# Reordering two engines in a recurrent stage, and splitting the first norms and loads of a four-layer kernel

## Chip, cores and metric

One core of a Trainium2 chip. The metric is the device time of one execution in microseconds (us); the core runs TensorE (PE, its weight loads PEld), VectorE (DVE), ScalarE (ACT), GpSimd (POOL) and SyncE (SP, which issues the DMAs here).

## The reference

2048 tokens (8 sequences of 256, width 128) go through four layers, each as `x = x + layernorm(layer(layernorm(x)))`: grouped attention, a 16-expert feed-forward layer, a recurrent layer of four steps, and an 8-expert layer. Cut to the parts that the change touches:

```python
def _L0_attn_ref(X, Wq, Wk, Wv, Wpost):
    Q = (X @ Wq).reshape(n, s, NUM_GROUPS, HEADS_PER_GROUP, KEY_WIDTH)
    K = (X @ Wk).reshape(n, s, NUM_GROUPS, KEY_WIDTH)
    V = (X @ Wv).reshape(n, s, NUM_GROUPS, VALUE_WIDTH)
...
def _mamba2(x, in_w, conv_w, conv_b, dt_bias, A_log, Dp, norm_w, out_w):
    zxbcdt = jnp.einsum('bld,de->ble', x, in_w)
    z, xBC = ...
    dt = jax.nn.softplus(zxbcdt[..., -NHEADS:] + dt_bias)
    xBC = jax.nn.silu(causal_conv(xBC, conv_w) + conv_b)
    h = h * exp(dt * A) + (dt * x) outer B ;  y = h . C        # over the sequence
    y = (y + Dp * xs) * jax.nn.silu(z)
    y = y * jax.lax.rsqrt(jnp.mean(y * y, axis=-1, keepdims=True) + EPS) * norm_w
    return jnp.einsum('ble,ed->bld', y, out_w)
for i in range(NUM_LAYERS):
    xn = _layernorm(x, ln_w[i], ln_b[i])
    x = x + _mamba2(xn, ...)
```

## The kernel before

Each engine has a program of its own, written out in Python loops; semaphores alone tie the engines together, and a program block ends with a barrier of all engines. So the order on an engine is the order of the code, and a step that waits holds up all that stands behind it on its engine.

**The start.** In the first block SP issues twelve loads: the tokens `x_all` in four groups of four tiles (L1671), then `Wv`, `Wkk`, `Wq` and `Wpost` (L1672 to L1680), all on one semaphore `attn_in`. The second block is `normalised_transposes` (L318): VectorE takes statistics of eight tiles (L77 to L82), GpSimd raises eight variances to the power -1/2 (L91), VectorE normalises (L348) only after the statistics of all 16 tiles; TensorE transposes four tiles at a time (L376) and multiplies by `Wv` (L368), after a wait for all eight weight loads. Attention (L94) follows behind another barrier; its first matmul is L172.

**The recurrent stage** (`mamba`, L1078) runs in 16 units of 512 tokens, four to a layer; a unit has two pairs `g = 2M + p`, p = 0 and 1, one sequence each. While pair g of unit M is worked on, the convolutions of unit U = M + 1 and the normalising of unit M + 2 are spread over the same turn. In one pair:

- TensorE: decays (L1142, the first matmul of a pair), B-C products (L1151), transposes of x (L1161), a convolution (L1197 to L1199), the carry (L1180, after VectorE's scan), the output of the pair before (L1170, L1173). With p = 0 then X0's convolution, L1207 and L1208, the transposes of unit M + 2 (L1214); with p = 1 Z1's convolution and L1227, and ahead of the pair the transpose L1220, which waits for ScalarE's Exp into `au`. Last the product (L1241, L1246), which waits for VectorE's weights `m_M`.
- The five convolutions and L1214 share two PSUM banks in the order BC, X0, XT, Z0, X1, Z1: XT (L1214) may start when ScalarE has read BC, Z1 when it has read Z0.
- VectorE: scan (L1358), `dtx` (L1360), with p = 0 `shift` (L1450) and the softplus (L1398 to L1405), then `mean_square` (L1365, waits for the output L1173), `weights` (L1372, L1375, wait for ScalarE's Exp L1287), `residual` (L1383, waits for GpSimd's power L1523), with p = 1 `statistics` (L1418 to L1423) and two more steps, last `gated` (L1440, L1444, waits for the product).
- ScalarE, p = 0: Exp of the scan (L1287), `normalise` (L1309, four tiles), Silu of B and C (L1299, L1300), Silu of X0 (L1302), Exp into `au` (L1335). L1299 and L1335 each load a function table first.
- GpSimd: sums, powers, and in some pairs the next layer's weights (`prepare`, L1496 to L1501, behind the power L1554 of the statistics).

Of the kernel before, what the change touches and what calls it, by code (L numbers as in the profile page):

```python
# [7 lines left out]
ALU = mybir.AluOpType  # L8
# [57 lines left out]
        return self.sems[-1]  # L66


def layer_norm_stats(v, mem, name, src, ready=lambda t: None):


    bn, merged = mem.sem(name + "_bn"), mem.sem(name + "_merged")
    for half in range(2):
        tiles = range(8 * half, 8 * half + 8)
        for t in tiles:
            ready(t)
            v.bn_stats(mem.stats[:, t, :], src(t)).then_inc(bn, 1)  # L77
        v.wait_ge(bn, 8 * half + 8)
        for t in tiles:
            v.bn_aggr(mem.mv[:, t, :], mem.stats[:, t, :]).then_inc(merged, 1)  # L80
        v.wait_ge(merged, 8 * half + 8)
        v.tensor_scalar(mem.var[:, 8 * half:8 * half + 8], mem.mv[:, 8 * half:8 * half + 8, 1], EPS, None,  # L82
                        ALU.add).then_inc(mem.var_ready, 1)


def layer_norm_power(g, mem, rstd_ready):

    for half in range(2):
        cols = slice(8 * half, 8 * half + 8)
        g.wait_ge(mem.var_ready, half + 1)  # L90
        g.tensor_tensor(mem.rstd[:, cols], mem.var[:, cols], mem.neg_half[:, cols], ALU.pow).then_inc(rstd_ready, 1)  # L91


def attention(nc, mem, x_all, w, later_loads):  # L94

# [9 lines left out]
    ident = mem.ident  # L105


    normalised_transposes(nc, mem, "a0", x_all, nT, mem.tokens_a, G * E, [w["Wv"][:]], w["attn_in"], w["attn_in_n"],
                          to=mem.big_c, x_in=mem.x_in)


    STEPS = G * TPB
# [12 lines left out]
    with nc.Block() as block:  # L125
# [39 lines left out]
        def _(pe):  # L165
# [14 lines left out]
            def emit(back, here):  # L180
# [28 lines left out]
                if back(4):  # L209
# [12 lines left out]
                                             start=(tt == 0), stop=(tt == 1))  # L222
                    last.then_inc(s["o_mm"], 1)

            project(0, 0, 0)
            steps(pe, emit, 4)

# [87 lines left out]
            steps(g, emit, 3)  # L315


def normalised_transposes(nc, mem, name, x_all, nT, tokens, width, products, weights_in, weights_n, to, x_in):  # L318

# [3 lines left out]

    GROUPS = 4
    ps, ident = mem.ps, mem.ident
    mem.var_ready = mem.sem(name + "_var_ready")
    rstd_ready = mem.sem(name + "_rstd_ready")
# [8 lines left out]
    with nc.Block() as block:  # L338
        @block.vector
        def _(v):  # L340
            def arrived(t):
                if t % 4 == 0:
                    v.wait_ge(x_in[t // 4], 16)

            layer_norm_stats(v, mem, name, lambda t: x_all[:, t, :], arrived)
            for t in range(16):
                v.wait_ge(rstd_ready, t // 8 + 1)
                v.tensor_scalar(tokens[:, t, :], x_all[:, t, :], mem.mv[:, t, 0:1], mem.rstd[:, t:t + 1],  # L348
                                ALU.subtract, ALU.mult).then_inc(n_ready, 1)
            v.wait_ge(n_ready, 16)  # L350

        @block.gpsimd
        def _(g):
            layer_norm_power(g, mem, rstd_ready)

        @block.tensor
        def _(pe):
# [720 lines left out]
def mamba(nc, mem, xm, at, conv_w):  # L1078
# [49 lines left out]
    with nc.Block() as block:  # L1128
# [152 lines left out]
        def _(a):  # L1281
# [39 lines left out]
            for M in range(-3, UNITS):  # L1321
                for p in range(2):
                    g, U = 2 * M + p, M + 1
                    if p == 0 and exists(U):
                        a.wait_ge(s["ax_ready"], U + 1)
                        a.activation(m.eu[:], m.ax[:], ACT.Exp, scale=-1.0).then_inc(s["u_ready"], 1)
                    if M >= 0:
                        exponentials(g)
                    if p == 0 and exists(U + 1):
                        normalise(U + 1)  # L1330
                    if p == 0 and exists(U):
                        silu(U, BC)
# [12 lines left out]
        @block.vector  # L1345
        def _(v):
# [110 lines left out]
            for M in range(-3, UNITS):  # L1457
                for p in range(2):
                    g, U = 2 * M + p, M + 1
                    if p == 1 and exists(U):  # L1460
                        decays_split(U)
                    if M >= 0:
                        begin(g, M, p)
                    if p == 0 and exists(U + 1):
                        shift(U + 1)
                    if p == 0 and exists(U):
                        softplus(U)
                    if g >= 1:
# [100 lines left out]
def program(nc, t, out):  # L1569
    with ExitStack() as ctx:  # L1570
# [40 lines left out]
        w["attn_in"], w["attn_in_n"] = mem.sem("attn_in"), 8 * 16  # L1611
        ident_zero = mem.sem("ident_zero")
        out_done = mem.sem("out_done")

# [33 lines left out]
        b1_at = [0, 32]  # L1648
        vec_in_n = 16 * (len(vector_rows) + 7)

        def later_loads(sp):

            sp.wait_ge(rows_zero, 2)
# [12 lines left out]
        with nc.Block() as block:  # L1666
            @block.sync
            def _(sp):
                x = t["L0_attn_X"].rearrange("b (t p) d -> p (b t) d", p=P)
                for g in range(4):  # L1670
                    sp.dma_start(x_all[:, 4 * g:4 * g + 4, :], x[:, 4 * g:4 * g + 4, :]).then_inc(mem.x_in[g], 16)  # L1671
                sp.dma_start(w["Wv"][:], t["L0_attn_Wv"]).then_inc(w["attn_in"], 16)  # L1672
                wk = t["L0_attn_Wk"].rearrange("d (g e) -> d g e", g=4)
                for r in range(2):
                    sp.dma_start(w["Wkk"][:, :, r, :], wk).then_inc(w["attn_in"], 16)
                sp.dma_start(w["Wq"][:], t["L0_attn_Wq"]).then_inc(w["attn_in"], 16)
                wpost = t["L0_attn_Wpost"].rearrange("(g u c e) d -> u c e g d", g=4, u=2, c=2)
                for u in range(2):
                    for c in range(2):
                        sp.dma_start(w["Wpost"][64 * u:64 * u + 64, c::2, :], wpost[u, c]).then_inc(w["attn_in"], 16)  # L1680

            @block.vector
            def _(v):
# [17 lines left out]
        attention(nc, mem, x_all, w, later_loads)  # L1701
# [70 lines left out]
```

## Time and profile before

| | us |
|---|---|
| time, median of 3 runs (lowest, highest) | 1255.43 (1253.04, 1256.14) |
| the profiled execution, its own time | 1252.33 |
| its span, first to last instruction | 1250.6 |
| PE busy in the span | 1117.0 (89%) |
| DVE, ACT, POOL busy | 770.3, 650.1, 429.0 |

The stages lie one behind the other: first norms to 27 us, attention to 290, experts to 575, the recurrent stage to 988, experts again to 1251. An engine's idle time is told with what ended it; "issue" means that the profile shows no release. A matmul's end is modelled, so a wait of TensorE is read from where its next matmul starts, and idle time of an engine that is not waited for costs nothing.

### The profile page before, as it was taken

Reading aid. Unit: us, or ns where it says so; the run is one execution under the profiler, and the core shown is the slowest. Engines: PE = TensorE matmul, PEld = TensorE weight load, DVE = VectorE, ACT = ScalarE, POOL = GpSimd, SP = SyncE. Lnnn points to the kernel's source line nnn. Section 1 sums busy time; section 2 is a strip of 40 time slices with the busy share of each in tenths; the row PEclk is TensorE's granted clock in tenths of the full one; section 3 lists DMA queues with packets and bytes.
Section 4 is the critical chain, followed back from the end, with each engine's and each line's share of the span. In section 5 each row is a group of like instructions: output and inputs, shape, how many; then the busy total and the mean of one; then the engine's idle time right before and its main releaser. Section 6 shows DMA issues by size and latency. Waiting matters only on the chain. (4 is left out here: it accounts for less than half of the span.)

```text
span 1250.6 us, 22581 instructions
## 1 busy us (share of the span) xinstructions
PE 1117.0 (89%) x7986; PEld 931.1 (74%) x7986; DVE 770.3 (62%) x2353; ACT 650.1 (52%) x1287; POOL 429.0 (34%) x475
## 2 busy tenths in 40 slices
PE   4899999996799999992999999999998369999996
PEld 3667777774699999991777777777776249999996
DVE  3577777773265646433578778778776436566534
ACT  2577777772243434431757657657664024454542
POOL 1355555553241411105354454454332235111101
PEclk9799999999699999995999999999999569999998
DMA  3200000001210000001000000000000111000000
GB/s 82 66 1 0 0 0 0 0 1 34 60 43 1 1 2 1 1 1 42 9 2 26 1 1 26 1 2 1 1 2 1 35 42 60 1 10 1 10 1 18
DMA packets 23626, 18.36 MB, mean 15 GB/s; under 512 B 3400, under 2 KB 22384, under 8 KB 23536
## 3 DMA queue, kind: packets, MB, share of 16 engines
q1 hardware_dynamic: 23536, 17.19, 4.6%
q8 instruction: 54, 0.88, 0.3%
q14 instruction: 36, 0.29, 0.1%
HBM read 16.13 MB, written 1.05 MB: 14 GB/s over the span
## 5 line engine op out<-in xcount | busy, mean ns | idle before, releaser
L625 DVE SCALAR_TENSOR_TENSOR tokens_a<-ps,gates,tokens_a 128x128 f32<-128x128 f32 x512 | 144.1, 344 | 213.6 <-PE ps L521 210.9
L313 POOL TENSOR_TENSOR probs<-probs,rden 128x1024 f32<-128x1024 f32 x64 | 121.3, 1895 | 145.1 <-DVE rden L291 145.1
L418 POOL TENSOR_TENSOR norm<-norm,neg_half 128x4 f32<-128x4 f32 x36 | 36.6, 1018 | 360.0 <-DVE norm L414 360.0
L551 ACT ACTIVATE tokens_b<-ps,cols 128x512 f32<-128x512 f32 x128 | 81.1, 684 | 124.9 <-PE ps L513 124.9
L551 ACT ACTIVATE f_hidden<-ps,cols 128x512 f32<-128x512 f32 x128 | 81.1, 684 | 100.3 <-PE ps L513 100.3
L521 PEld LDWEIGHTS ps<-f_W,f_hidden 128*128 128x128 f32 x1024 | 123.9, 191 | 5.4 <-ACT f_hidden L551 0.4
L521 PEld LDWEIGHTS ps<-e_W,tokens_b 128*128 128x128 f32 x1024 | 124.0, 192 | 5.0
L242 ACT ACTIVATE probs<-ps,nm 128x256 f32<-128x256 f32 x256 | 118.3, 481 | 13.3 <-DVE nm L285 13.3
L521 PE MATMUL ps<-f_W,f_hidden 128*128 128x128 f32 x1024 | 124.5, 275 | 0.0
L521 PE MATMUL ps<-e_W,tokens_b 128*128 128x128 f32 x1024 | 124.4, 275 | 0.0
L235 ACT COPY probsT<-ps 128x1024 f32<-128x1024 f32 x64 | 64.8, 1013 | 70.2 <-PE ps L207 70.1
L285 DVE TENSOR_REDUCE nm<-ps 128x4 f32<-128x1024 f32 x64 | 78.0, 1219 | 19.3 <-PE ps L199 19.3
L1197 PE MATMUL ps<-m_xh,m_Wh 128*128 128x512 f32 x192 | 80.3, 418 | 7.3 <-POOLq L1503 6.9
L1198 PE MATMUL ps<-m_xh,m_Wl 128*128 128x512 f32 x192 | 77.1, 402 | 0.0
L1199 PE MATMUL ps<-m_xl,m_Wh 128*128 128x512 f32 x192 | 77.1, 401 | 0.0
L1358 DVE TENSOR_TENSOR_SCAN m_M<-ps,limit 128x1024 f32<-128x1024 f32 x32 | 73.1, 2285 | 0.5
L207 PE MATMUL ps<-ident,probs 128*128 128x128 f32 x512 | 70.4, 281 | 1.0 <-ACT probsT L235 1.0
L219 PE MATMUL ps<-probsT,tokens_b 128*64 128x256 f32 x512 | 69.4, 392 | 0.6 <-DVE heads_out L274 0.6
L1343 ACT ACTIVATE m_sq<-m_y 128x512 f32<-128x512 f32 x32 | 20.2, 632 | 89.5 <-DVE m_y L1444 89.5
L207 PEld LDWEIGHTS ps<-ident,probs 128*128 128x128 f32 x512 | 55.3, 141 | 10.6 <-issue 2.5
L1518 POOL TENSOR_TENSOR m_sum<-m_sq 128x256 f32<-128x256 f32 x32 | 23.5, 735 | 107.8 <-ACT m_sq L1343 106.4
L172 PEld LDWEIGHTS ps<-big_a,Wq 128*128 128x128 f32 x256 | 35.0, 198 | 32.9 <-DVE Ql L266 24.0
(229 smaller groups left out, 2665.8 us busy)
## 6 DMA issues: line engine op xcount, KB each, us to landing
e_W<-in_L_ffn_w_dram SPq DMA_DIRECT2D x32, 128.0 KB, 2.3
f_W<-in_L_ffn_w_dram SPq DMA_DIRECT2D x32, 128.0 KB, 2.4
m_cw<-in_L_attn_conv_w_dram SPq DMA_DIRECT2D x4, 768.0 KB, 4.1
in_all<-in_L_attn_in_w_dram SPq DMA_DIRECT2D x1, 1288.0 KB, 7.2
x_all<-in_L_attn_X_dram SPq DMA_DIRECT2D x4, 256.0 KB, 3.6
out_dram<-x_all SPq DMA_DIRECT2D x4, 256.0 KB, 2.3
Wq<-in_L_attn_Wq_dram SPq DMA_DIRECT2D x1, 512.0 KB, 5.1
Wpost<-in_L_attn_Wpost_dram SPq DMA_DIRECT2D x4, 128.0 KB, 5.2
```

What stands on the lines that cost most here:

```text
L207: last = pe.transpose(T[:, tt, h, :], pr[:, j3 % 4, h, tt * P:(tt + 1) * P], ident[:])
L219: last = pe.matmul(O[64 * u:64 * u + 64, :, :].rearrange("p c s -> p (c s)"), Vb[:, tt, j4 // 2, :], pT[:, j4 % 2, tt, 2 * u:2 * u + 2, :] ...
L242: last = a.activation(pr[:, j % 4, h, :], S[:, j % 2, i, :], ACT.Exp, bias=nm[:, j % 2, i:i + 1], accum_out=den[:, j % 4, h:h + 1])
L285: v.tensor_reduce(nm[:, j % 2, :], S[:, j % 2, :, :], AX.X, ALU.max, negate=True).then_inc(s["max_ready"], 1)
L313: g.tensor_tensor(slot, slot, rden[:, j1 % 4, :].rearrange("p (w o) -> p w o", o=1).broadcast_to([P, W, 256]), ALU.mult).then_inc(s["n_rea ...
L521: last = pe.matmul(self.Y[:, j % 2, t * P:(t + 1) * P], mem.hidden[:, j % 2, h, t * P:(t + 1) * P], mem.W2[:, unit, h, :], start=(h == 0), ...
L551: last = a.activation(self.mem.hidden[:, k % 2, h, :], self.H[:, k % 2, h, :], self.func, bias=self.bias_of(n, h))
L625: last = v.scalar_tensor_tensor(out=acc[:, t, :], in0=self.Y[:, j % 2, t * P:(t + 1) * P], scalar=self.gates(of)[:, t, gate:gate + 1], in1 ...
L1197: pe.matmul(out, wh, xh[:, :, t], start=(k == 0), stop=False)
L1198: pe.matmul(out, wl, xh[:, :, t], start=False, stop=False)
L1199: last = pe.matmul(out, wh, xl[:, :, t], start=False, stop=(k == len(terms) - 1))
L1358: v.tensor_tensor_scan(m.M[:, par, :], decay, mem.limit[:].rearrange("p k t -> p (k t)"), RESET, ALU.add, ALU.max).then_inc(s["scan_ready" ...
```

## The change

Five edits. (1) SP's first block issues `x_all` alone; `weight_loads` moves the other eight issues into the second block, with `Wv` on a semaphore of its own, and attention waits for the other seven at its start. (2) The first norms go by quarters: statistics, power and normalising of four tiles, each quarter's normalising behind the statistics of the next. (3) VectorE in the recurrent stage: `shift` stands ahead of `begin` (the scan), `weights` ahead of `mean_square`, `statistics` ahead of `residual`. (4) ScalarE: Silu of B and C stands ahead of `normalise`. (5) The helpers of the half-wise norms go. No arithmetic changes.

```diff
@@ normalised_transposes
+            def statistics(g):
+                v.wait_ge(x_in[g], 16)
+                for t in range(4 * g, 4 * g + 4):
+                    v.bn_stats(mem.stats[:, t, :], x_all[:, t, :]).then_inc(bn, 1)
...
+            statistics(0)
+            for g in range(1, GROUPS):
+                statistics(g)
+                normalise(g - 1)
+            normalise(GROUPS - 1)
             v.wait_ge(n_ready, 16)
+
+        @block.sync
+        def _(sp):
+            more_loads(sp)
@@ attention, tensor
+            pe.wait_ge(w["attn_in"], w["attn_in_n"])
             project(0, 0, 0)
@@ mamba, scalar
+                    if p == 0 and exists(U):
+                        silu(U, BC)
                     if p == 0 and exists(U + 1):
                         normalise(U + 1)
                     if p == 0 and exists(U):
-                        silu(U, BC)
                         silu(U, X0)
@@ mamba, vector
+                    if p == 0 and exists(U + 1):
+                        shift(U + 1)
                     if p == 1 and exists(U):
                         decays_split(U)
                     if M >= 0:
                         begin(g, M, p)
-                    if p == 0 and exists(U + 1):
-                        shift(U + 1)
                     if p == 0 and exists(U):
                         softplus(U)
-                    if g >= 1:
-                        mean_square(g - 1)
                     if M >= 0:
                         weights(g)
                     if g >= 1:
-                        residual(g - 1)
+                        mean_square(g - 1)
                     if p == 1 and exists(U + 2):
                         statistics(U + 2)
+                    if g >= 1:
+                        residual(g - 1)
@@ program
+        def weight_loads(sp):
+            sp.dma_start(w["Wv"][:], t["L0_attn_Wv"]).then_inc(w["values_in"], 16)
+            wk = t["L0_attn_Wk"].rearrange("d (g e) -> d g e", g=4)
+            for r in range(2):
+                sp.dma_start(w["Wkk"][:, :, r, :], wk).then_inc(w["attn_in"], 16)
...
```

What VectorE has in a row behind a second pair's `dtx`, before (`m_ms` is the mean square, `tokens_a` the residual, `m_stats` to `m_veps` the statistics):

```order
L1360 TENSOR_TENSOR m_dtx<-ps,m_sp 128x512
L1365 TENSOR_SCALAR m_ms<-ps 128x2
L1372 TENSOR_TENSOR m_M<-m_M,ps 128x1024
L1375 TENSOR_TENSOR m_M<-ps,m_G 128x512
L1383 SCALAR_TENSOR_TENSOR tokens_a<-ps,m_rs,tokens_a 128x128 x2
L1418 BN_STATS m_stats<-tokens_a 128x6 x4
L1421 BN_AGGR m_mv<-m_stats 128x2 x4
L1423 TENSOR_SCALAR m_veps<-m_mv 128x4
```

The same place after:

```order
L1355 TENSOR_TENSOR m_dtx<-ps,m_sp 128x512
L1367 TENSOR_TENSOR m_M<-m_M,ps 128x1024
L1370 TENSOR_TENSOR m_M<-ps,m_G 128x512
L1360 TENSOR_SCALAR m_ms<-ps 128x2
L1413 BN_STATS m_stats<-tokens_a 128x6 x4
L1416 BN_AGGR m_mv<-m_stats 128x2 x4
L1418 TENSOR_SCALAR m_veps<-m_mv 128x4
L1378 SCALAR_TENSOR_TENSOR tokens_a<-ps,m_rs,tokens_a 128x128 x2
```

The two weights (`m_M`) moved ahead of the mean square, and the residual behind the statistics. VectorE from the end of a second pair to the softplus of the next unit's first, before:

```order
L1444 TENSOR_TENSOR m_y<-m_yD,m_gT 128x512
L1358 SCALAR_TENSOR_TENSOR m_M<-ps,limit 128x1024
L1360 TENSOR_TENSOR m_dtx<-ps,m_sp 128x512
L1450 SCALAR_TENSOR_TENSOR m_shift<-m_mv,m_rstd 128x4
L1398 TENSOR_SCALAR m_poly<-m_eu 128x16
```

and after:

```order
L1439 TENSOR_TENSOR m_y<-m_yD,m_gT 128x512
L1445 SCALAR_TENSOR_TENSOR m_shift<-m_mv,m_rstd 128x4
L1353 SCALAR_TENSOR_TENSOR m_M<-ps,limit 128x1024
L1355 TENSOR_TENSOR m_dtx<-ps,m_sp 128x512
L1393 TENSOR_SCALAR m_poly<-m_eu 128x16
```

The shift moved from behind `dtx` to ahead of the scan. ScalarE in a first pair from the Exp of the scan to the Exp into `au`, before:

```order
L1287 ACTIVATE m_M<-m_M 128x1024
L1309 ACTIVATE m_xn<-tokens_a,m_shift,m_rstd 128x128 x4
L1299 ACT_TABLE_LOAD
L1299 ACTIVATE m_B<-ps,cols 64x512
L1300 ACTIVATE m_C<-ps,cols 64x512
L1302 ACTIVATE m_xs<-ps,cols 128x512
L1335 ACT_TABLE_LOAD
L1335 ACTIVATE au<-ps 128x16
```

and after:

```order
L1281 ACTIVATE m_M<-m_M 128x1024
L1293 ACT_TABLE_LOAD
L1293 ACTIVATE m_B<-ps,cols 64x512
L1294 ACTIVATE m_C<-ps,cols 64x512
L1303 ACTIVATE m_xn<-tokens_a,m_shift,m_rstd 128x128 x4
L1296 ACTIVATE m_xs<-ps,cols 128x512
L1330 ACT_TABLE_LOAD
L1330 ACTIVATE au<-ps 128x16
```

The four normalising steps (`m_xn`) moved behind B and C; the table loads are as many as before.

## Rows read from the trace of the kernel before

**Rows 1.** The page, granted TensorE clock in 40 slices, tenths of full.
```profile
PEclk9799999999699999995999999999999569999998
```

**Rows 2.** Busy time per window: start:end, length, engines, clock, DMA share, GB/s.
```profile
616.00:960.00 344.00, 328.56 (x2306) 267.47 (x2306) 271.34 (x668) 228.60 (x346) 159.48 (x170) 1.00 0.02 6
```

**Rows 3.** Timeline, first 30 us: start, length, engine, line, operation [idle before <-releaser].
```profile
0.80 2.09 SPq L1671 DMA_DIRECT2D x_all<-in_L_attn_X_dram  x4
...
5.52 2.61 SPq L1680 DMA_DIRECT2D Wpost<-in_L_attn_Wpost_dram  x4
...
8.82 1.64 DVE L77 BATCH_NORM_STATS2 stats<-x_all 128x6 f32<-128x128 f32 x8 [7.36 <-PEq L1666]
...
14.94 2.05 PE L376 MATMUL ps<-ident,tokens_a 128*128 128x128 f32 x8 [14.94 <-DVE tokens_a L348]
...
26.77 0.68 PE L172 MATMUL ps<-big_a,Wq 128*128 128x128 f32 x4 [1.35 <-PEq L338]
```

**Rows 4.** The tile x_all in the first 15 us, its four loads.
```profile
DMA to landing us min/median/max: 2.8/3.6/4.4
```

**Rows 5.** Chain of waits, one quarter's norm elsewhere: start, length, what.
```profile
988.13 0.88 DVE norm L409 x4
...
989.70 1.02 POOL norm L418
...
990.75 1.13 DVE tokens_a L423 x4
```

**Rows 6.** Waits, 616 to 960 us: total us, times, longest.
```profile
PE ps L1214 <- ACT m_C L1300: 5.7, 13, 0.4
...
PE ps L1197 <- issue: 3.9, 14, 0.3
...
ACT m_xs L1302 <- PE ps L1199: 1.7, 1, 1.7
...
PE ps L1180 <- DVE m_M L1358: 1.6, 6, 0.3
...
PE ps L1220 <- ACT au L1335: 0.5, 1, 0.5
```

**Rows 7.** Timeline of TensorE, each pair's first matmul.
```profile
700.73 0.73 PE L1142 MATMUL ps<-m_blkA,select 128*128 128x512 f32 x2
...
713.39 0.71 PE L1142 MATMUL ps<-m_blkA,select 128*128 128x512 f32 x2
...
724.06 0.73 PE L1142 MATMUL ps<-m_blkA,select 128*128 128x512 f32 x2
...
934.91 0.73 PE L1142 MATMUL ps<-m_blkA,select 128*128 128x512 f32 x2
...
946.60 0.71 PE L1142 MATMUL ps<-m_blkA,select 128*128 128x512 f32 x2
```

**Rows 8.** Timeline of VectorE, the same two pairs.
```profile
714.26 0.69 DVE L1444 TENSOR_TENSOR m_y<-m_yD,m_gT 128x512 f32<-128x512 f32 x1
...
720.64 0.16 DVE L1365 TENSOR_SCALAR m_ms<-ps 128x2 f32<-128x2 f32 x1 [2.27 <-PE ps L1173]
...
722.98 0.86 DVE L1418 BATCH_NORM_STATS2 m_stats<-tokens_a 128x6 f32<-128x128 f32 x4
...
726.18 0.89 DVE L1444 TENSOR_TENSOR m_y<-m_yD,m_gT 128x512 f32<-128x512 f32 x1
...
726.99 2.28 DVE L1358 TENSOR_TENSOR_SCAN m_M<-ps,limit 128x1024 f32<-128x1024 f32 x1
```

**Rows 9.** Timeline of ScalarE, the four normalising steps.
```profile
706.75 1.64 ACT L1309 ACTIVATE m_xn<-tokens_a,m_shift,m_rstd 128x128 f32<-128x128 f32 x4
```

**Rows 10.** Timeline of GpSimd, next layer's weights, first and third step.
```profile
725.51 1.00 POOL L1496 TENSOR_TENSOR m_cw<-m_cw,in_all 128x384 f32<-128x384 f32 x1
...
727.51 1.02 POOL L1498 TENSOR_TENSOR m_Wl<-m_cw,m_Wh 128x384 fp32r<-128x384 f32 x1
```

**Rows 11.** Waits of TensorE, 946 to 980 us: total us, times, longest.
```profile
PE ps L1241 <- DVE m_M L1375: 5.2, 3, 2.0
```

More of the change, by code:

```diff
@@ L66, in sem, with attention @@
         return self.sems[-1]
[L69 to L94, printed above, removed]
+def attention(nc, mem, x_all, w, weight_loads, later_loads):
     NB, TPB = 8, 2
@@ L105, in attention @@
     ident = mem.ident
-    normalised_transposes(nc, mem, "a0", x_all, nT, mem.tokens_a, G * E, [w["Wv"][:]], w["attn_in"], w["attn_in_n"],
-                          to=mem.big_c, x_in=mem.x_in)
+    normalised_transposes(nc, mem, "a0", x_all, nT, mem.tokens_a, G * E, [w["Wv"][:]], w["values_in"], 16,
+                          to=mem.big_c, x_in=mem.x_in, more_loads=weight_loads)
     STEPS = G * TPB
@@ L315, in _, with normalised_transposes @@
             steps(g, emit, 3)
-def normalised_transposes(nc, mem, name, x_all, nT, tokens, width, products, weights_in, weights_n, to, x_in):
+def normalised_transposes(nc, mem, name, x_all, nT, tokens, width, products, weights_in, weights_n, to, x_in, more_loads):
     GROUPS = 4
     ps, ident = mem.ps, mem.ident
-    mem.var_ready = mem.sem(name + "_var_ready")
-    rstd_ready = mem.sem(name + "_rstd_ready")
+    bn, merged, var_ready, rstd_ready = (mem.sem(name + "_" + s) for s in ("bn", "merged", "var_ready", "rstd_ready"))
     n_ready, nT_mm, nT_sb, l_mm, copy_sb = (mem.sem(name + "_" + s) for s in ("n_ready", "nT_mm", "nT_sb", "l_mm", "copy_sb"))
@@ L340, in _, with normalise @@
         def _(v):
[L341 to L349, printed above, removed]
+            def statistics(g):
+                v.wait_ge(x_in[g], 16)
+                for t in range(4 * g, 4 * g + 4):
+                    v.bn_stats(mem.stats[:, t, :], x_all[:, t, :]).then_inc(bn, 1)
+                v.wait_ge(bn, 4 * g + 4)
+                for t in range(4 * g, 4 * g + 4):
+                    v.bn_aggr(mem.mv[:, t, :], mem.stats[:, t, :]).then_inc(merged, 1)
+                v.wait_ge(merged, 4 * g + 4)
+                v.tensor_scalar(mem.var[:, 4 * g:4 * g + 4], mem.mv[:, 4 * g:4 * g + 4, 1], EPS, None, ALU.add).then_inc(var_ready, 1)
+            def normalise(g):
+                v.wait_ge(rstd_ready, g + 1)
+                for t in range(4 * g, 4 * g + 4):
+                    v.tensor_scalar(tokens[:, t, :], x_all[:, t, :], mem.mv[:, t, 0:1], mem.rstd[:, t:t + 1],
+                                    ALU.subtract, ALU.mult).then_inc(n_ready, 1)
+            statistics(0)
[3 more added lines that the diff above has]
+            normalise(GROUPS - 1)
             v.wait_ge(n_ready, 16)
+        @block.sync
+        def _(sp):
+            more_loads(sp)
         @block.gpsimd
         def _(g):
-            layer_norm_power(g, mem, rstd_ready)
+            for q in range(GROUPS):
+                cols = slice(4 * q, 4 * q + 4)
+                g.wait_ge(var_ready, q + 1)
+                g.tensor_tensor(mem.rstd[:, cols], mem.var[:, cols], mem.neg_half[:, cols], ALU.pow).then_inc(rstd_ready, 1)
         @block.tensor
@@ L1610, in program @@
         mem.x_in, mem.consts_ready = [mem.sem(f"x_in{g}") for g in range(4)], mem.sem("consts_ready")
-        w["attn_in"], w["attn_in_n"] = mem.sem("attn_in"), 8 * 16
+        w["attn_in"], w["attn_in_n"], w["values_in"] = mem.sem("attn_in"), 7 * 16, mem.sem("values_in")
         ident_zero = mem.sem("ident_zero")
@@ L1649, in program @@
         vec_in_n = 16 * (len(vector_rows) + 7)
+        def weight_loads(sp):
[3 more added lines that the diff above has]
+                sp.dma_start(w["Wkk"][:, :, r, :], wk).then_inc(w["attn_in"], 16)
+            sp.dma_start(w["Wq"][:], t["L0_attn_Wq"]).then_inc(w["attn_in"], 16)
+            wpost = t["L0_attn_Wpost"].rearrange("(g u c e) d -> u c e g d", g=4, u=2, c=2)
+            for u in range(2):
+                for c in range(2):
+                    sp.dma_start(w["Wpost"][64 * u:64 * u + 64, c::2, :], wpost[u, c]).then_inc(w["attn_in"], 16)
         def later_loads(sp):
@@ L1671, in _ @@
                     sp.dma_start(x_all[:, 4 * g:4 * g + 4, :], x[:, 4 * g:4 * g + 4, :]).then_inc(mem.x_in[g], 16)
[L1672 to L1680, printed above, removed]
             @block.vector
@@ L1699, in _ @@
                                 fill=1.0, base=0, channel_multiplier=1).then_inc(mem.consts_ready, 1)
-        attention(nc, mem, x_all, w, later_loads)
+        attention(nc, mem, x_all, w, weight_loads, later_loads)
         mem.end_phase()
```

## The prediction

> **What bounds the kernel now.** I read the page first, then the windows by stage, then the waits of TensorE, then the order in time at two places. TensorE is the bound nearly everywhere: from 616 to 960 us, inside the recurrent stage, it is busy 328.56 of 344 us at a granted clock of 1.00 [rows 2]. So 15.4 us of idle time is what a new order can win there, and only the part that TensorE waits for. The waits say which part [rows 6]: 5.7 us in 13 waits where the transposes of the next unit (L1214) wait for ScalarE's C; 3.9 us in 14 waits ahead of L1197, where no releaser shows and which by the code is Z1 waiting for Z0's Silu; 1.6 us where the carry waits for VectorE's scan. A matmul's end is modelled, so I measure by starts: a first pair takes 713.39 - 700.73 = 12.66 us and the second 724.06 - 713.39 = 10.67 [rows 7]. From 700.73 to 934.91 are ten units, 23.42 each, so a first pair is 12.75 on average.
>
> The other place is the start. VectorE sits idle for 7.36 us and begins at 8.82, released by the barrier [rows 3]. That barrier waits for SP, which issues the last load of Wpost until 5.52 + 2.61 = 8.13; the tokens were issued from 0.80 to 2.89 and a group lands 2.8 to 4.4 us after its issue [rows 4], so all lie there by about 2.4 + 4.4 = 6.8, the first by 3.6. TensorE starts at 14.94, for want of normalised tokens [rows 3].
>
> **The start, step by step.** With four loads in the first block its barrier falls at 2.89 + (8.82 - 8.13) = 3.6, when the first group lands too. A quarter's statistics take 989.70 - 988.13 = 1.57 to GpSimd's power, of which VectorE is held for some 1.4, the power 1.02, normalising about 1.1 [rows 5]. VectorE then runs: statistics 0 from 3.7, statistics 1 from 5.1, normalising 0 from 6.5 to 7.6, statistics 2, normalising 1 until 10.1, statistics 3, normalising 2 until 12.6, normalising 3 until 13.7. Each power hides behind the next statistics, but the last one, which costs some 0.1. Wv is issued at 3.6; by the span of landings of x_all it lands at 6.4 to 8.0, so the first transposes start at 7.7 to 8.1. TensorE has its second group at 10.1 + 0.15 and ends that group's transposes, at the pace of before (2.05 for eight), at 11.3. Before, they end at 14.94 + 2.05 = 16.99 and the first matmul of attention follows at 26.77, 9.78 later without a wait for VectorE. The third and fourth group (12.6, 13.7) come before they are needed, so attention starts at 11.3 + 9.8 = 21.1. The page's clock is at 0.9 and 0.7 in the first two slices [rows 1]: TensorE's first matmuls run partly at the lower level, and now they come thinner, with a gap of a microsecond behind the first group. I give 0.7 of the 5.7 back for that, between 0 (same level as before) and 2 (two groups' products at the lower level). The other seven loads are issued by about 9 and land by about 13.4 at the longest landing; attention needs them at 21, so the wait added there costs nothing. SP's small loads behind them come earlier, not later. **The start gives 5.0, between 3.7 and 5.7.**
>
> **The recurrent stage, step by step.** In a second pair VectorE waits 2.27 us, doing nothing, for the mean square at 720.64, and weights and residual come before the statistics at 722.98 [rows 8]. The weights need only ScalarE's Exp, so now they fill that wait, and the statistics start right behind the mean square, at about 720.8: 2.2 earlier. The gated product of that pair then no longer waits for VectorE: its last step m_y starts at 726.18, which is 2.12 after the next pair's first matmul, against 714.26 - 713.39 = 0.87 at the other border, where VectorE was free. So scan, Exp and all that follows on ScalarE come 1.25 earlier, less 0.1 for the shift ahead of the scan. The scan from 726.99 for 2.28 moves to about 725.8, its end to 728.1; the carry no longer waits, and neither do the transposes L1214.
>
> How short a first pair can get is shown by one that has no statistics in front of it and neither normalising nor L1214 in it: 946.60 - 934.91 = 11.69 [rows 7]. There ScalarE waits 1.7 for the convolution of X0 [rows 6], the only wait of that kind, and the four normalising steps take 1.64 [rows 9]: they fit into that hole. TensorE waits 0.5 there for the Exp into au [rows 6], which takes most of L1214. With the shift and a semaphore or two I take 11.8; the ends are 11.69 and, if nothing came of it, 12.75. Thirteen such pairs (the waits of L1214) give 13 x 0.95 = 12.4.
>
> Putting B and C ahead of normalising I cost at nothing: L1214 waits for both, and ScalarE does the same work with one table load in front of either order, so the last of the two ends at the same time. In the very first unit the convolution BC is late and normalising, done before it until now, stands behind it: 0.3 lost, at most the 1.64 of its length. The mean square behind the weights costs the first pairs a residual that waits for GpSimd's power with nothing in between, about 1 us of VectorE; it is covered by the wait for the product that stands there now.
>
> GpSimd takes something back. Six of the thirteen first pairs follow a pair in which GpSimd prepares weights behind its power; there m_y takes 0.89 while L1496 of 725.51 runs, against 0.69 [rows 8, 10]. GpSimd's power follows the statistics, so this work comes 2.2 earlier too and m_y only 1.15: m_y at 725.0 meets the third step, which ran at 727.51 for 1.02 and would now start at 725.0 to 725.3. Whoever is first goes; I take 0.5 a pair, between 0 and 1.0, so 3.0 in all. On this the Trainium skill speaks against the change: "SBUF — State Buffer", section "SBUF: two separate sides", has VectorE instructions with two SBUF inputs and GpSimd instructions that read SBUF share a port pair as a lock, the loser blocked for the whole instruction. The 0.20 by which m_y is longer agrees with that in direction, and by that rule the six pairs would lose the full 1.0 wherever GpSimd is first.
>
> The wait ahead of Z1 stays: from the product of the first pair over gated, scan, Exp, table load and Silu nothing is shortened, and second pairs keep 10.67.
>
> At the end of the stage no convolutions fill TensorE, and it waits 5.2 us in three waits, the longest 2.0, for the weights, which stand behind the mean square [rows 11]. Weights right after the Exp free all three at best; one may stay bound by the Exp, so 3.2 to 5.2, I take 4.2.
>
> **The sum.** 5.0 + 12.4 - 3.0 - 0.3 + 4.2 = 18.3. The profiled execution took 1252.33 (span 1250.6) and would take 1234.0; the median of the runs, 3.1 higher, goes from 1255.4 to 1237.
>
> **The rivals.**
> *ScalarE keeps the bound in the first pair.* The transposes wait for ScalarE's chain, which is not shortened in itself; should it start no earlier (m_sq, table load and Exp not following the scan), only the carry's wait goes, some 0.3 a pair. Against it: at 934.91 the pair with an early scan is 1 us shorter. Gain 5.0 + 4 + 4.2 = 13, median 1242. Chance 0.15.
> *The lock.* m_y is blocked by the whole third step in the six pairs, and by some 0.3 in nine second pairs, where the preparing also ends near m_y: 3 + 2.7 less, 1243. For it: the 0.89. Chance 0.10. By the skill's rule on the port pair this is what happens when GpSimd issues first.
> *The start gives nothing*, because attention's first steps run at the lower clock (the 0.7 in the second slice [rows 1]) until TensorE is dense, and that moves later: 1242. Chance 0.05.
> *Slower.* The shift now stands ahead of the scan and waits for GpSimd's power of the statistics (L1554). Should GpSimd be held up, by the mean square that now comes later or by weights, each us that the power ends after the gated product is lost in 13 units. By my times the power ends at 723.4 and the shift is due at 725.7: 2.3 of room. Late by 4.2, 1.9 past it, it costs 25 and the kernel would take 1262; it decides from 3.7 on. Chance 0.03.
>
> **How the numbers follow.** The forecast, 1237, has 0.67; its own range, from the ends above (5.7 or 3.7, 0 or 6, 5.2 or 3.2, plus the 3 us by which runs of before differ), is 1231 to 1242. The range that should hold 8 in 10 is 1229 to 1244: it takes in the first three rivals. About 0.3%, 3.8 us, is what a measurement of this kernel can tell from no change, so faster means below 1251.6: all but the slower rival and mixtures of misses, 0.93; within 0.3% 0.04, slower 0.03.
>
> **What would show it.** VectorE's first statistics at 3.6 to 3.8, TensorE's first matmul near 7.8, attention's first near 21.8. First pairs of 11.7 to 11.9 us, 12.3 in the six, second pairs still 10.6 to 10.7 with the wait ahead of L1197 as before. No wait of L1214 and of the carry; the wait of L1241 at the end at 1 us or less. VectorE's m_y at 0.69, or longer only where GpSimd prepares. Wrong if first pairs stay above 12.5, if L1214 waits for normalising instead of C, or if the shift shows a wait for L1554.

## The result, and the profile after

| | before | after |
|---|---|---|
| median (lowest, highest), us | 1255.18 (1253.04, 1256.14), 4 runs | 1235.1 (1234.9, 1237.23), 4 runs |
| ratio to before | | 0.9846 (95% interval 0.9829 to 0.9863) |
| the profiled execution, its own time | 1252.33 | 1237.23 |

The kernel is 20.1 us faster by the medians, where 18 was forecast. The profiled execution of after is the longest of its four (mean clock 0.944; the other three have 0.947 and take 1234.9 to 1235.24), so the two profiles differ by only 15.1. The first lines of the page after, with busy time, share and instructions, and the granted clock in 40 slices, as [rows 1]:

```profile
span 1235.5 us, 22585 instructions
PE 1115.3 (90%) x7986; PEld 933.9 (76%) x7986; DVE 779.1 (63%) x2355; ACT 651.9 (53%) x1287; POOL 431.2 (35%) x477
...
PEclk9799999998699999996899999999999569999999
```

TensorE's busy time over the whole span is that of before within 1.7 us, but that is a sum of stages that moved in opposite directions. The windows by stage tell which; columns as in [rows 2]. After, named by what fills most of each window (start, attention, experts, recurrent stage from its first pair on, experts):

```profile
0.00:22.25 22.25, 11.72 (x49) 9.54 (x49) 10.06 (x58) 7.48 (x9) 4.88 (x11) 1.00 0.46 112
22.25:278.00 255.75, 248.86 (x2042) 177.88 (x2043) 176.22 (x377) 175.53 (x561) 124.12 (x92) 0.96 0.03 9
278.00:605.00 327.00, 279.22 (x1906) 252.30 (x1904) 149.61 (x615) 122.63 (x199) 79.97 (x130) 0.91 0.06 19
605.00:972.00 367.00, 347.47 (x2443) 286.59 (x2442) 300.50 (x706) 242.23 (x361) 169.55 (x181) 0.98 0.02 5
972.00:1235.50 263.50, 227.97 (x1552) 207.64 (x1552) 142.71 (x600) 104.04 (x159) 52.70 (x64) 0.91 0.07 21
```

The same windows of the kernel before, without its start, which ends at 26.77 [rows 3]:

```profile
26.77:283.20 256.43, 248.44 (x2042) 177.45 (x2042) 176.08 (x377) 175.83 (x561) 124.21 (x92) 0.96 0.03 9
283.20:607.85 324.65, 277.81 (x1906) 250.86 (x1905) 149.87 (x615) 122.79 (x198) 79.95 (x130) 0.92 0.06 19
607.85:988.10 380.25, 353.30 (x2443) 287.32 (x2442) 292.29 (x706) 239.82 (x361) 167.90 (x181) 0.97 0.02 5
988.10:1250.60 262.50, 226.97 (x1552) 206.71 (x1552) 142.66 (x600) 104.20 (x159) 52.80 (x64) 0.92 0.07 21
```

The start gives 4.5, attention 0.7 and the recurrent stage 13.25; the two windows of the experts take 2.35 and 1.0 longer. In them TensorE is busy 1.4 and 1.0 us longer with the same 1906 and 1552 matmuls, at a mean clock of 0.91 instead of 0.92: the sum, 4.5 + 0.7 - 2.35 + 13.25 - 1.0, is the 15.1 of the two profiles. Most of the 2.35 lies in one run of matmuls right behind attention, before and after:

```profile
296.28 7.41 PE L682 MATMUL ps<-Wpost,heads_out 128*128 128x128 f32 x64 [0.41 <-ACT cols L720]
...
291.03 9.04 PE L676 MATMUL ps<-Wpost,heads_out 128*128 128x128 f32 x64 [0.41 <-ACT cols L714]
```

The same 64 matmuls take 1.63 us longer; the mean granted clock around them, from 283.20 to 304.45 before and from 278.00 to 300.84 after, is 1.00 and 0.93. Another 0.5 lies in the lead-in of the recurrent stage, which stands at the end of this window and which the change does touch: from the stage's first statistics to its first pair it is 32.54 before and 33.04 after.

In the recurrent stage TensorE's busy time falls by 5.8 with the same 2443 matmuls. A matmul's end is modelled, so a shorter wait can show there as less busy time. From the second to the fourteenth of the 16 units, at a granted clock of 1.00 in both kernels, the time by starts falls by 9.5 us, from 304.63 to 295.14, while the listed waits of TensorE fall only from 10.8 to 5.9. That is why the units are measured by starts below.

The start after, in order of time, as [rows 3]:

```profile
3.89 0.87 DVE L319 BATCH_NORM_STATS2 stats<-x_all 128x6 f32<-128x128 f32 x4 [2.42 <-DMA x_all<-in_L_attn_X_dram]
...
7.93 1.09 PE L370 MATMUL ps<-ident,tokens_a 128*128 128x128 f32 x4 [7.93 <-DVE tokens_a L329]
...
10.26 1.12 PE L370 MATMUL ps<-ident,tokens_a 128*128 128x128 f32 x4 [1.24 <-DVE tokens_a L329]
...
11.17 3.62 PE L362 MATMUL ps<-Wv,big_a 128*128 128x256 f32 x8
...
22.25 0.68 PE L147 MATMUL ps<-big_a,Wq 128*128 128x128 f32 x4 [1.35 <-PEq L313]
```

VectorE begins 4.93 us earlier and now waits for the tokens themselves, not for the barrier. TensorE has its second group at 10.26, and attention starts 4.52 earlier.

The waits of the recurrent stage after, 613 to 957 us, as [rows 6] (L1208 is before's L1214, L1191 its L1197, L1174 the carry, L1235 the product, L1303 the normalising):

```profile
DVE tokens_a L1378 <- POOL m_rs L1518: 14.0, 17, 0.8
...
PE ps L1191 <- issue: 3.3, 14, 0.4
...
PE ps L1208 <- ACT m_xn L1303: 2.9, 6, 0.5
...
PE ps L1235 <- DVE m_M L1370: 1.7, 2, 1.1
```

The thirteen waits of the next unit's transposes are six, and the residual waits for GpSimd, as foreseen, with room in front of the product. The six are the pairs behind which GpSimd prepares weights. By TensorE's first matmuls, as [rows 7], with what VectorE and GpSimd do at the border of 718.41, as [rows 8, 10]:

```profile
696.08 0.73 PE L1136 MATMUL ps<-m_blkA,select 128*128 128x512 f32 x2
...
707.84 0.71 PE L1136 MATMUL ps<-m_blkA,select 128*128 128x512 f32 x2
...
715.18 0.86 DVE L1413 BATCH_NORM_STATS2 m_stats<-tokens_a 128x6 f32<-128x128 f32 x4
...
716.74 1.01 POOL L1549 TENSOR_TENSOR m_rstd<-m_veps,neg_half 128x4 f32<-128x4 f32 x1 [0.69 <-DVE m_veps L1418]
...
718.41 0.73 PE L1136 MATMUL ps<-m_blkA,select 128*128 128x512 f32 x2
...
719.43 0.69 DVE L1439 TENSOR_TENSOR m_y<-m_yD,m_gT 128x512 f32<-128x512 f32 x1
719.57 1.42 POOL L1493 TENSOR_TENSOR m_Wl<-m_cw,m_Wh 128x384 fp32r<-128x384 f32 x1
...
720.04 0.97 DVE L1445 SCALAR_TENSOR_TENSOR m_shift<-m_mv,m_rstd 128x4 f32<-128x4 f32 x1
...
720.93 2.28 DVE L1353 TENSOR_TENSOR_SCAN m_M<-ps,limit 128x1024 f32<-128x1024 f32 x1
...
728.72 0.66 PE L1208 MATMUL ps<-ident,m_xn 128*128 128x128 f32 x4 [0.47 <-ACT m_xn L1303]
...
730.98 0.71 PE L1136 MATMUL ps<-m_blkA,select 128*128 128x512 f32 x2
```

The first pair of the seven takes 707.84 - 696.08 = 11.76 here, that of the six 730.98 - 718.41 = 12.57. The statistics start 3.23 us ahead of the next pair (718.41 - 715.18), before 724.06 - 722.98 = 1.08 [rows 7, 8]. Then a new wait, which no list of waits shows because it lies inside an instruction: the shift, 128x4, takes 0.97 us. It ends when GpSimd's third preparing step ends (720.04 + 0.97 = 721.01, 719.57 + 1.42 = 720.99), and the scan stands behind it. In the other seven first pairs the shift takes 0.155 to 0.157.

### The profile page after: what moved, and what is told of

The parts are those of the page before. It is cut to its first block and busy times, and to the rows that moved or that the text cites. A ratio compares the mean times of both kernels' runs of the same rounds, so it can differ in the third digit from the quotient of the medians.

```text
span 1235.5 us, 22585 instructions
## 1 busy us (share of the span) xinstructions
PE 1115.3 (90%) x7986; PEld 933.9 (76%) x7986; DVE 779.1 (63%) x2355; ACT 651.9 (53%) x1287; POOL 431.2 (35%) x477
## 5 line engine op out<-in xcount | busy, mean ns | idle before, releaser
L1191 PE MATMUL ps<-m_xh,m_Wh 128*128 128x512 f32 x192 | 79.9, 416 | 8.0 <-POOLq L1498 8.0
L505 PE MATMUL ps<-f_high,f_W1h 128*128 128x512 f32 x128 | 56.7, 443 | 0.0
L505 PE MATMUL ps<-e_high,e_W1h 128*128 128x512 f32 x128 | 56.3, 440 | 0.0
```

Of the source, the lines that this page charges most:

```text
L505: pe.matmul(out, mem.W1h[:, n, half], mem.xh[:, q % 2, :], start=True, stop=False)
L1191: pe.matmul(out, wh, xh[:, :, t], start=(k == 0), stop=False)
```

## The experiments

Seven first pairs follow a pair in which GpSimd prepares no weights, six follow one in which it does. The table gives the time of a first pair, of one of the seven and of the six, of the second pair behind each, and of the whole recurrent stage from its first matmul to the next norm's first statistics, all from the first matmuls of the pairs.

| kernel | seven: first + second | six: first + second | stage |
|---|---|---|---|
| before | 12.65 + 10.67 | 12.85 + 10.68 | 380.28 |
| after | 11.76 + 10.57 | 12.57 + 10.55 | 367.02 |
| shift behind the scan | 11.71 + 10.64 in all | | 361.80 |
| third step a memset | 11.76 + 10.59 | 11.77 + 10.59 | 361.05 |
| third step a long memset | 11.77 + 10.57 | 11.76 + 10.59 | 361.14 |
| third step a copy | 11.76 + 10.59 | 12.07 + 10.55 | 363.22 |
| ScalarE's order as before | 11.67 + 10.66 | 12.44 + 10.61 | 365.90 |
| both as before | 11.67 + 10.66 in all | | 362.62 |
| weights alone | 11.89 + 10.61 | 12.10 + 10.61 | 364.99 |

**The shift back behind the scan.** The theory: the shift in its new place meets GpSimd's third step. The rival: ScalarE's order, or m_y held as predicted.

```diff
-                    if p == 0 and exists(U + 1):
-                        shift(U + 1)
                     if p == 1 and exists(U):
                         decays_split(U)
                     if M >= 0:
                         begin(g, M, p)
+                    if p == 0 and exists(U + 1):
+                        shift(U + 1)
```

> Theory: in the six first pairs that follow GpSimd's preparing, the shift, which the change put ahead of the scan, is held by GpSimd's third preparing step (0.97 us instead of 0.16 in the trace of after) and the scan with it. With the shift behind dtx again the six pairs fall from 12.57 us to 11.8 and the kernel from 1235.1 to about 1230.5. Rival: it is m_y or the power that makes these pairs long; then they stay at 12.5 and the kernel at 1235.

Measured: 1229.11 us (1228.66 to 1229.78), ratio 0.9787 (0.9769 to 0.9804), 6.0 less than after. VectorE and GpSimd at the border of 715.01, where a pair's first matmul starts:

```profile
716.04 0.69 DVE L1439 TENSOR_TENSOR m_y<-m_yD,m_gT 128x512 f32<-128x512 f32 x1
716.65 2.28 DVE L1353 TENSOR_TENSOR_SCAN m_M<-ps,limit 128x1024 f32<-128x1024 f32 x1
...
719.43 0.15 DVE L1445 SCALAR_TENSOR_TENSOR m_shift<-m_mv,m_rstd 128x4 f32<-128x4 f32 x1
...
716.16 1.44 POOL L1493 TENSOR_TENSOR m_Wl<-m_cw,m_Wh 128x384 fp32r<-128x384 f32 x1
```

The scan starts right behind m_y and runs beside the third step without harm; the shift takes 0.15, and the six pairs are as short as the seven. This version beats both kernels. It doesn't show yet what in the third step holds the shift.

**What holds the shift.** The third step is replaced by something that keeps GpSimd busy and reads nothing from SBUF, and by something that reads one tile of SBUF instead of two.

```diff
-                    prep.link(gp.tensor_tensor(m.Wl[:, l % 2, k, :], m.cw[:, k, :], ..., ALU.subtract))
+                    if l == 0:
+                        prep.link(gp.tensor_tensor(m.Wl[:, l % 2, k, :], m.cw[:, k, :], ..., ALU.subtract))
+                    else:
+                        prep.link(gp.memset(m.Wl[:, l % 2, k, :].bitcast(F32), 0.0))
```

> The changed kernel, with GpSimd's third preparing step replaced, for layers 2 to 4 of the recurrent stage, by a memset of the same 128x384 tile: it writes and reads nothing from SBUF. Left out is the low part of those layers' convolution weights, which is zero here. Theory (the six long first pairs come from the shift, which has two SBUF inputs and is held while GpSimd's third step reads SBUF): the shift takes 0.16 in all pairs and all thirteen first pairs take 11.8, so 1235.1 - 6 x 0.81 = 1230.2. Rival (it is the place of the shift or GpSimd being busy at all that delays it): the six stay at 12.4 to 12.6, 1235.

Measured: 1231.62 (1229.8 to 1231.94), ratio 0.9815 (0.9797 to 0.9833). GpSimd and VectorE at one of the six borders:

```profile
716.13 0.69 DVE L1439 TENSOR_TENSOR m_y<-m_yD,m_gT 128x512 f32<-128x512 f32 x1
716.74 0.15 DVE L1445 SCALAR_TENSOR_TENSOR m_shift<-m_mv,m_rstd 128x4 f32<-128x4 f32 x1
...
716.26 0.42 POOL L1496 MEMSET m_Wl<- 128x384 f32 x1
```

All thirteen first pairs take 11.77, and the shift 0.15 in each. But the memset is over at 716.26 + 0.42 = 716.68, before the shift is due, so this run shows that the third step is the cause, not yet that a step which only writes would leave the shift alone. The copy, which reads one tile, put in the memset's place:

```diff
-                        prep.link(gp.memset(m.Wl[:, l % 2, k, :].bitcast(F32), 0.0))
+                        prep.link(gp.tensor_copy(m.Wl[:, l % 2, k, :], m.cw[:, k, :]))
```

> The changed kernel, with the same step replaced by a copy of one 128x384 SBUF tile: one SBUF input instead of two. The low part of the convolution weights of layers 2 to 4 is so replaced by the whole weights. Theory: any reading step of GpSimd holds the shift, so it is held until the copy ends; the copy is no longer than the subtraction (the second step, a copy of this size, shows how long), and the six pairs stay above 11.9 by what is left of the copy when the shift is due. Rival (the lock needs two inputs on GpSimd's side, or is no lock): the shift takes 0.16, pairs 11.8, 1230.2 as with the memset.

Measured: 1232.57 (1231.86 to 1232.99), ratio 0.982 (0.9802 to 0.9839).

```profile
717.61 0.46 DVE L1445 SCALAR_TENSOR_TENSOR m_shift<-m_mv,m_rstd 128x4 f32<-128x4 f32 x1
...
717.14 0.92 POOL L1496 CAST m_Wl<-m_cw 128x384 fp32r<-128x384 f32 x1
```

The shift again ends with GpSimd's step (718.07 and 718.06); it takes 0.46 in all six and 0.155 in the seven, and the six pairs 12.07. So the delay goes with what is left of GpSimd's step when the shift is due: 0.97, 0.46, 0.15 give 12.57, 12.07, 11.77. Last, a memset that is still running then, again in the place of the short one:

```diff
-                        prep.link(gp.memset(m.Wl[:, l % 2, k, :].bitcast(F32), 0.0))
+                        prep.link(gp.memset(m.Wl[:, l % 2, :, :].bitcast(F32), 0.0))
```

> As the run with the memset in the place of GpSimd's third preparing step, but the memset covers all four tiles of the layer (128x1536), so that GpSimd still writes, and reads nothing, while the shift is due; the short memset was over 0.06 us ahead of it. Left out is again the low part of the convolution weights of layers 2 to 4, which is zero. At the short memset's pace (0.42 for 384 columns) it takes up to 1.7 us, from 1.0 ahead of the pair's scan to 0.7 and more into it. Theory (only a GpSimd step that reads SBUF holds the shift): m_y 0.69 and shift 0.15 to 0.16 beside it, six pairs 11.8, time 1230 to 1231.6. Rival (any GpSimd step that uses SBUF holds it until it ends): shift 0.8 to 1.2, six pairs 12.4 to 12.8, 1234 to 1236.

Measured: 1230.5 (1229.82 to 1231.42), ratio 0.9804 (0.9788 to 0.982).

```profile
716.01 0.69 DVE L1439 TENSOR_TENSOR m_y<-m_yD,m_gT 128x512 f32<-128x512 f32 x1
716.62 0.16 DVE L1445 SCALAR_TENSOR_TENSOR m_shift<-m_mv,m_rstd 128x4 f32<-128x4 f32 x1
716.69 2.28 DVE L1353 TENSOR_TENSOR_SCAN m_M<-ps,limit 128x1024 f32<-128x1024 f32 x1
...
716.13 1.38 POOL L1496 MEMSET m_Wl<- 128x1536 f32 x1
```

The memset runs from 716.13 to 717.51, over m_y's end, the whole shift and the first of the scan, and none of them is longer for it. GpSimd being busy, or writing, is not what holds the shift; the two steps of this size that read SBUF do.

**ScalarE's order.** Undone alone, and together with the shift:

```diff
-                    if p == 0 and exists(U):
-                        silu(U, BC)
                     if p == 0 and exists(U + 1):
                         normalise(U + 1)
                     if p == 0 and exists(U):
+                        silu(U, BC)
                         silu(U, X0)
```

> ScalarE normalises ahead of B and C again, the rest as after. Theory: the order of the two costs and gains nothing, first pairs 11.76 and 12.57 as after, 1235 us. Rival: B and C first frees the transposes; then these wait again, first pairs are 0.4 to 0.6 longer and the kernel is at 1241 to 1243.

> Both undone, so that of the recurrent stage only VectorE's weights, mean square, statistics and residual stand in the new order. Theory: the same as with the shift alone undone, 1230.5. Rival (the ScalarE order matters once the scan is not late): 2 to 6 us more than with the shift alone undone.

Measured: 1233.59 (1232.99 to 1235.04), ratio 0.9821 (0.98 to 0.9841), and with the shift moved too 1229.46 (1228.89 to 1230.89), ratio 0.9793 (0.9772 to 0.9814), beside 1229.11 with the new order. The order moves 0.09 between the two pairs of a unit (11.67 + 10.66 with the old one, 11.76 + 10.57 with the new), and a unit of the seven stays at 22.33. It is worth nothing that these runs can tell.

**The two parts alone.** The first kernel is the changed one with the start of before, the second the kernel before with the start of after.

> The start as before, the recurrent stage as after. Theory: the two parts add up. The stage gave 13.3 us between its first pair and the first statistics behind it, so 1255.2 - 13 = 1242; a rival by which the parts disturb each other through TensorE's clock puts it at 1238 or 1245.

> The kernel before with the edits of the start alone (loads by need, first norms by quarters). In the profile of the changed kernel attention's first matmul starts at 22.25 us instead of 26.77, and attention ends 5.2 earlier. Theory: the start is worth 4.5, so the kernel takes 1250.5, attention starts at 22.2, and with the recurrent part alone (1242.0) the parts add to the changed kernel's 1235.1 only if the start gives 6 or more in the median; if it gives 4.5, about 2 us are left over as interplay or as the spread of the runs. Rival: the lower clock takes the start back behind it (1254).

Measured: the recurrent part alone 1242.01 (1240.33 to 1243.14), ratio 0.9892 (0.9871 to 0.9913); the start alone 1250.07 (1249.74 to 1250.87), ratio 0.996 (0.9945 to 0.9975), attention from 21.91. The parts give 13.0 and 5.1, together 18.1 of 20.1; the 2.0 left over are within the intervals, of which each is about 2 us to either side.

**The start taken apart.** Loads alone and quarters alone, each put into the kernel before. The expectations give their times for kernels with the changed recurrent part; those that ran have the recurrent part of before, so the start of attention and the difference from before are what they test.

```diff
+        @block.sync
+        def _(sp):
+            more_loads(sp)
...
-                sp.dma_start(w["Wv"][:], t["L0_attn_Wv"]).then_inc(w["attn_in"], 16)
...
```

> The changed kernel with its weight loads in the second block, but the first norms by halves again. Theory: the early barrier is what frees the start, and quarters only let TensorE begin earlier. VectorE starts at 3.9, statistics of 16 tiles to about 9, the first half normalised from about 9 to 11, TensorE's first transposes near 10.3 in one dense run, attention's first matmul at 22 to 23.5: time 1235 to 1236.5. Rival (the prediction's step, that quarters carry the 5 us by giving TensorE its second group early): attention at 24 to 25, time 1238.

```diff
+            statistics(0)
+            for g in range(1, GROUPS):
+                statistics(g)
+                normalise(g - 1)
+            normalise(GROUPS - 1)
```

> The changed kernel with all twelve loads back in the first block; the first norms by quarters stay. Theory: VectorE starts at 8.8 as in the kernel before, all tokens and Wv are there, transposes from about 12.9 instead of 14.94, attention's first matmul near 25.5 to 26.5, so the start gives only 0.5 to 1.5 and the kernel takes 1238.5 to 1240. Rival: quarters give the greater part of the 4.5, 1236.

Measured beside 1255.17 of before: loads alone 1251.75 (1249.11 to 1252.09), ratio 0.9966 (0.9952 to 0.9979); quarters alone 1253.85 (1253.03 to 1255.62), ratio 0.9993 (0.9983 to 1.0003). The transposes of the start and attention's first matmul, loads alone:

```profile
10.24 2.06 PE L381 MATMUL ps<-ident,tokens_a 128*128 128x128 f32 x8 [10.24 <-DVE tokens_a L349]
...
23.20 0.68 PE L172 MATMUL ps<-big_a,Wq 128*128 128x128 f32 x4 [1.36 <-PEq L339]
```

and quarters alone:

```profile
13.05 1.11 PE L365 MATMUL ps<-ident,tokens_a 128*128 128x128 f32 x4 [13.05 <-DMA Wpost<-in_L_attn_Wpost_dram]
15.22 1.12 PE L365 MATMUL ps<-ident,tokens_a 128*128 128x128 f32 x4 [1.06 <-DVE tokens_a L328]
...
26.42 0.68 PE L147 MATMUL ps<-big_a,Wq 128*128 128x128 f32 x4 [1.36 <-PEq L312]
```

Against 26.77 [rows 3] the loads win 3.6 and the quarters 0.35. Quarters alone give TensorE its tokens earlier, but the one semaphore for all weights holds it until Wpost has landed. With the loads out of the way the quarters are worth 23.20 - 22.25 = 0.95 in after, 1.3 in the kernel with the start alone. One and the same start brings attention at 26.77 in one execution and at 27.66 in another (before, and weights alone below), so only the loads' 3.6 stands clear of that spread. By the times, too, the quarters are not told from nothing: the interval of quarters alone takes in 1, and loads alone and the start alone have intervals that overlap.

**One line of the recurrent stage.** The weights ahead of the mean square, in the kernel before, and nothing else:

```diff
-                    if g >= 1:
-                        mean_square(g - 1)
                     if M >= 0:
                         weights(g)
+                    if g >= 1:
+                        mean_square(g - 1)
```

> The kernel before with one line moved: VectorE's weights ahead of the mean square. Residual, statistics, shift and ScalarE as before. Theory: in a second pair the weights fill the wait for the mean square, so the statistics start where residual lets them: residual waits for GpSimd's power (mean square at 720.6, power about 1 us behind it), statistics from about 722 instead of 723, so first pairs gain 0.4 to 0.9 of the 0.95 (12.0 to 12.4), and the tail gains the whole 3.8: time 1240 to 1246. Rival: all of the first pairs' gain hangs on the statistics ahead of the residual; then only the tail moves, 1251.

Measured: 1239.94 (1237.84 to 1240.54), ratio 0.9875 (0.9855 to 0.9895), just under the 1240 to 1246 that were expected, as the seven first pairs take 11.89 where 12.0 to 12.4 was set. VectorE in a second pair:

```profile
717.36 1.22 DVE L1372 TENSOR_TENSOR m_M<-m_M,ps 128x1024 f32<-128x1024 f32 x1 [0.54 <-ACT m_M L1287]
718.50 0.68 DVE L1375 TENSOR_TENSOR m_M<-ps,m_G 128x512 f32<-128x512 f32 x1
719.12 0.16 DVE L1365 TENSOR_SCALAR m_ms<-ps 128x2 f32<-128x2 f32 x1
720.10 0.61 DVE L1383 SCALAR_TENSOR_TENSOR tokens_a<-ps,m_rs,tokens_a 128x128 f32<-128x128 f32 x2 [0.82 <-POOL m_rs L1523]
720.63 0.86 DVE L1418 BATCH_NORM_STATS2 m_stats<-tokens_a 128x6 f32<-128x128 f32 x4
```

The wait of 2.27 for the mean square [rows 8] is gone, and 0.82 for GpSimd's power has come in its place, ahead of the statistics. This one line brings 15.2 us, no less than the whole recurrent part of the change, which adds a gain (statistics ahead of the residual) and a loss (the shift). The gain is what the version with the shift behind the scan has over this one in the stage, 364.99 - 361.80 = 3.2. The kernel with both shift and ScalarE's order as before differs from this one in the stage by the statistics ahead of the residual alone, and over those 13 units it has 293.74 - 290.45 = 3.3.

## Why the prediction was right, and where not

The total, 1237 against 1235.1, rests on the mechanism that was named: VectorE idled for the mean square in front of work that others waited for. By steps:

- **The start**, 5.0 (3.7 to 5.7). VectorE at 3.89 (3.6 to 3.8 predicted), TensorE at 7.93 (near 7.8), the second group at 10.26 (10.25), attention at 22.25 (21.8). The gain is 4.5 in the profile of after, 4.9 with the start alone. What was given back by the lower clock was sized at 0.7; the first eight products take 3.62 us after against 1.89 for the next eight. But they take 3.47 also in the kernel with the weights alone, whose start is that of before and whose attention begins at 27.66, so this term differs between executions of one and the same start by almost 1 us. The reading behind it doesn't hold: the slices of 0.9 and 0.7 [rows 1] reach to 62 us, and the granted clock reads 1.00 up to attention's first matmul in both kernels; it is 0.50 from 31 to 45 us before and from 27 to 45 after. So the lower level on record lies in attention. That a lower clock slows the first eight products is not shown, only their pace is.
- **The first pairs**, 12.4 less 3.0. The seven take 11.76 where 11.8 was set. The statistics came 3.23 - 1.08 = 2.15 earlier (2.2), and m_y 719.43 - 718.41 = 1.02 behind the pair's first matmul (0.87).
- **The step that failed** is the one on GpSimd: "m_y at 725.0 meets the third step", 0.5 a pair. m_y takes 0.69 in every pair and is always first; it makes the third step longer (1.42 against 1.02 [rows 10]), and that step then holds the instruction behind m_y, the shift, for 0.8. So the six pairs lose 12.57 - 11.76 = 0.81 each, 4.9 in all instead of 3.0, inside the stated 0 to 6. The shift had been costed at 0.1; putting it ahead of the scan is the one edit that the runs show to cost time, and the text looked for its danger in a wait for the power L1549, which doesn't occur: the power ends at 717.75, 2.3 ahead of the shift, as worked out. On this the rule from the Trainium skill ("SBUF — State Buffer", section "SBUF: two separate sides") was the better guide, taken to every VectorE instruction with two SBUF inputs and not only to the large one: whoever is first keeps the ports for its whole instruction, and the traces agree, with the third step stretched by 0.40 behind m_y, the shift at 0.97 and 0.46 behind the subtraction and the copy, and at 0.16 beside the memset, which reads nothing.
- **A sign that misled.** "Wrong if L1214 waits for normalising instead of C": it does, in the six, 2.9 us. With ScalarE's order undone the same six wait for C, 2.6 us; the wait shows that ScalarE started late, not which of its steps is to blame. That order was costed at nothing, and it is worth nothing.
- **The second pairs** were to keep 10.67 and take 10.55 to 10.59. The wait ahead of L1191 is 3.3 us in 14, beside 3.9 before. The runs put 0.09 of this down to ScalarE's order, which gives it to the first pairs. Over a unit the difference cancels with the step that failed: 13 x 23.42 became 7 x 22.33 + 6 x 23.12, a gain of 9.4, and 12.4 - 3.0 is 9.4 by luck.
- **The tail**, 4.2 (3.2 to 5.2). From the start of the third pair from the end to the norm's first statistics it is 988.13 - 946.60 = 41.53 before and 972.01 - 934.29 = 37.72 after: 3.8. But the same code takes 41.5 to 43.2 in the four profiles that have the old order there (before, the start alone, loads alone, quarters alone) and 37.0 to 38.1 in the nine that have the new one, by the means 42.6 - 37.4 = 5.2, and the term was set low. The step behind it was half right. The product's wait went as foreseen, by 4.1, but the prediction didn't price what came in its place: the carry waits 3.6 for the scan where it waited 1.8. TensorE's idle time in this stretch falls only from 13.16 to 10.72; the other 1.4 is the same 178 matmuls at a mean clock of 0.80 instead of 0.75, which the prediction did not count on. The 5.2, with 4.9 for the start and 9.4 for the pairs, makes 19.5 of the 20.1. The waits at the end of after, 943 to 975 us, as [rows 11]:

```profile
PE ps L1174 <- DVE m_M L1353: 3.6, 2, 1.8
PE ps L1164 <- POOL m_sum L1513: 3.2, 1, 3.2
PE ps L1235 <- DVE m_M L1370: 1.1, 1, 1.1
```

The product's wait fell from 5.2 to 1.1, near the foreseen 1; the carry's wait for the scan is what is late next. The wait for GpSimd's sum is as long before, where it lies at 980 us, behind the end of [rows 11].
- **The very first unit**, 0.3 lost. Its convolution lies in the lead-in of the stage, which takes 0.5 longer (33.04 against 32.54). But profiles with ScalarE's old order there range from 30.8 to 32.9 and those with the new one from 32.6 to 33.0, so the runs don't say how much of it the order costs.
- **The rivals.** ScalarE as the lasting bound falls by the seven pairs of 11.76, the start that gives nothing by 1250.07 with the start alone. The lock came true in part, at another instruction and without the loss in second pairs. The slower case didn't come near.

What stays open: why the granted clock is lower for a few microseconds more in the windows of the experts in the profile of after, and higher in its tail. Only one execution of each kernel has a profile, so whether the others share this is not known.

## What to carry to other kernels

Where an engine waits inside a step, look for the work behind it that needs less: one moved line brought three quarters of this gain. Before putting a short instruction at the head of a chain, list what the engine that shares its ports runs at that moment, since a 0.15 us step then costs what is left of the neighbour's. Such a loss stands in no list of waits: compare the duration of the same instruction between repeats of the loop.

## What was not expected of the hardware

A VectorE instruction of 128x4 took 0.97 us instead of 0.15 beside a GpSimd subtraction of 128x384, 0.46 beside a copy, and each time both ended within 0.02 us of each other; beside a memset that ran for 1.38 it took 0.16. The scan, which reads PSUM and one SBUF tile, took 2.28 beside the same subtraction, as it did without it. Nor does every GpSimd step that reads SBUF show as a delay: the power L1549, 128x4 from 716.74 to 717.75, lay over VectorE's 128x512 subtraction L1406 of two SBUF tiles, which took 0.69 at 717.38, as it does elsewhere.
